# Four units of a gated recurrence issued singly within the last round of attention

**Profiler page.** The page is one execution under the profiler, slowest core; times in us unless marked ns, Lnnn a source line. Parts: engine busy times, 40 slices in busy tenths (PEclk is TensorE's granted clock), DMA queues, the critical chain, the costliest instruction groups (busy, mean ns, idle before and its releaser), DMA issues. The chain is left out here.

```text
span 1327.6 us, 34568 instructions
## 1 busy us (share of the span) xinstructions
PE 1221.5 (92%) x14200; PEld 977.9 (74%) x14200; DVE 879.4 (66%) x2063; ACT 630.5 (47%) x1177; POOL 331.2 (25%) x311
## 2 busy tenths in 40 slices
PE   3789999999998878379999999999999999999995
PEld 2466666767664433169999999999978888888883
DVE  6787888878764499877666666666554555555552
ACT  2377777777766679523333333333323333333331
POOL 1446465565441389800000000000010000000000
PEclk9799999999999989789999999999999999999995
DMA  9012232423121100049999999999800000000000
GB/s 354 1 50 97 90 127 73 137 81 121 50 66 65 64 0 0 0 146 397 397 391 363 359 371 363 372 364 363 317 3 18 11 19 10 19 11 19 11 19 18
DMA packets 82507, 190.40 MB, mean 143 GB/s; under 512 B 4144, under 2 KB 15536, under 8 KB 82096
## 3 DMA queue, kind: packets, MB, share of 16 engines
q1 hardware_dynamic: 82352, 188.21, 39.2%
HBM read 162.76 MB, written 25.17 MB: 142 GB/s over the span
## 5 line engine op out<-in xcount | busy, mean ns | idle before, releaser
L1301 ACT ACTIVATE g<-ph,b 128x256 f32<-128x256 f32 x256 | 121.6, 475 | 255.1 <-PE ph L1490 255.1
L615 DVE TENSOR_REDUCE mx<-pR 128x4 f32<-128x1024 f32 x128 | 156.4, 1225 | 65.6 <-PE pR L793 64.0
L1707 DVE STREAM_TRANSPOSE preT<-pr 128x64 f32<-128x64 f32 x256 | 64.0, 250 | 163.7 <-PE pr L1602 163.4
L1682 ACT ACTIVATE hs<-preT 128x32 f32<-128x32 f32 x256 | 58.7, 229 | 210.6 <-DVE preT L1707 210.6
L1410 DVE CAST ghi<-g 128x256 fp32r<-128x256 f32 x256 | 74.8, 292 | 124.9 <-ACT g L1301 124.7
L1488 PE MATMUL ph<-xhi,w 128*128 128x256 f32 x512 | 145.9, 285 | 6.7 <-DMA w<-weight_halves 6.7
L1506 PE MATMUL py<-ghi,w 128*128 128x256 f32 x512 | 145.4, 284 | 0.5 <-DVE glo L1412 0.5
L1489 PE MATMUL ph<-xlo,w 128*128 128x256 f32 x512 | 145.7, 285 | 0.0
L1490 PE MATMUL ph<-xhi,w 128*128 128x256 f32 x512 | 145.6, 284 | 0.0
L1507 PE MATMUL py<-glo,w 128*128 128x256 f32 x512 | 144.9, 283 | 0.0
L1508 PE MATMUL py<-ghi,w 128*128 128x256 f32 x512 | 144.9, 283 | 0.0
(11 more groups left out here) (217 smaller groups left out, 2940.3 us busy)
## 6 DMA issues: line engine op xcount, KB each, us to landing
w<-weight_halves SPq DMA_DIRECT2D x132, 1024.0 KB, 8.0
weight_halves<-wparts SPq DMA_DIRECT2D x40, 512.0 KB, 3.9
modw<-in_ew SPq DMA_DIRECT2D x32, 256.0 KB, 4.5
xn<-in_x_tok SPq DMA_DIRECT2D x4, 1024.0 KB, 12.3
XT<-in_x_dm SPq DMA_DIRECT2D x2, 2048.0 KB, 13.8
out_dm<-raw SPq DMA_DIRECT2D x16, 256.0 KB, 2.0
modw<-in_sw SPq DMA_DIRECT2D x8, 256.0 KB, 4.2
raw<-in_sw SPq DMA_DIRECT2D x2, 1024.0 KB, 6.2
```

The lines of the kernel that those rows point to most:

```text
L615: nc.vector.reduce_max(mx[:, :, 2 * j:2 * j + 2].rearrange("p t s -> p s t"), pR[k][:].rearrange("p s (t k) -> p s t k", t=TC), AX.X).then ...
L1301: nc.scalar.activation(g[:, t % RING], ph[t % RING][:, 0:T], ACT.Gelu_apprx_tanh, bias=b1[:, n, f:f + 1]).then_inc(gelu_done, 1)
```

**Old kernel.**

| what | us |
|---|---|
| time, median of 3 runs (lowest to highest) | 1328.88 (1326.4 to 1329.46) |
| the profiled execution: its own time | 1329.37 |
| its span in the trace | 1327.6 |
| VectorE busy, whole span | 879.4 (66%) |
| ScalarE busy, whole span | 630.5 (47%) |
| from 472 to 562 us (90 us): VectorE busy | 85.97 |
| from 472 to 562 us: GpSimd busy | 82.37 |
| from 472 to 562 us: ScalarE busy | 70.77 |
| from 472 to 562 us: TensorE busy | 63.52 |

**Computes.**

```python
x = x + _L0_cond_ref(...)   # attention with 16 heads; its output times a gate, added to x
x = x + _L1_cond_ref(...)   # the gated recurrence below
x = x + _L2_cond_ref(...)   # mixture of experts, top 2 of 4, and a shared expert
x = x + _L3_cond_ref(...)   # recurrent layer, tanh(x Wx + h Wh + b)

def _L1_cond_ref(input_seq, initial_hidden, W_f, b_f, W_i, b_i, W_h, b_h):
    EPS = 1e-08
    forget_gate = jax.nn.sigmoid(jnp.einsum('bsd,hd->bsh', input_seq, W_f) + b_f)
    input_gate = jax.nn.sigmoid(jnp.einsum('bsd,hd->bsh', input_seq, W_i) + b_i)
    gate_sum = forget_gate + input_gate + EPS
    forget_norm = forget_gate / gate_sum
    input_norm = input_gate / gate_sum
    candidate = jnp.einsum('bsd,hd->bsh', input_seq, W_h) + b_h
    new_info = input_norm * candidate
    log_ret = jnp.log(forget_norm + EPS)
    log_cumprod = jnp.cumsum(log_ret, axis=1)
    ...
    scaling = jnp.exp(log_cumprod[:, -1:, :] - padded[:, :-1, :])
    hidden = jnp.cumsum(scaling * new_info, axis=1)
    hidden = hidden + jnp.exp(log_cumprod) * initial_hidden[:, None, :]
    return hidden
```

**Modification.** Four units instead of two (EARLY_UNITS) share the first set of PSUM banks and are issued within the last round of attention, five as to the products and gates. The generators that gave out a unit's work in fixed pieces become functions for single operations, and the last round of each engine's list is written out with them. The attention's fills of the three rotating banks get new numbers in that round. new_info is written in place, over the candidate's product in its bank, where it had a buffer of its own; the product of the next unit in that bank therefore waits for the last product (hid_ready) where it waited for new_info (new_ready). From unit 5 on, each engine's list has one fixed order per unit.

```diff
--- before.py
+++ after.py
...
 QUADS = HEADS // 4
-LAST = [(B - 1, "scores", 0), (B - 1, "scores", 1), (B - 1, "scores", 2), (B - 1, "scores", 3), (B - 1, "norm_rows", 0),
-        (B - 1, "scores", 4), (B - 1, "scores", 5), (B - 1, "scores", 6), (B - 1, "out_rows", 0), (B - 1, "scores", 7),
-        (B - 1, "project", 0), (B, "norm_rows", 0), (B, "out_rows", 0), (B, "project", 0)]
+LAST = [(B - 1, "scores", 0, 1), (B - 1, "scores", 1, 0), (B - 1, "norm_rows", 0, 0), (B - 1, "scores", 2, 1),
+        (B - 1, "scores", 3, 0), (B - 1, "out_rows", 0, 1), (B - 1, "project", 0, 1), (B - 1, "scores", 4, 0),
+        (B - 1, "scores", 5, 1), (B - 1, "scores", 6, 0), (B - 1, "scores", 7, 1), (B, "norm_rows", 0, 1),
+        (B, "out_rows", 0, 1), (B, "project", 0, 1)]
...
-    for n, key in enumerate(LAST):
-        FILLED[key] = n % 2, count[n % 2]
-        count[n % 2] += 1
+    for r, kind, j, k in LAST:
+        FILLED[r, kind, j] = k, count[k]
+        count[k] += 1
...
+            rec.add_gates(4)
+            rec.add_hidden(1)
+            rec.add_from_first(2)
+            rec.add_hidden(2)
+            for n in range(4, B):
+                if n + 1 < B:
+                    rec.add_gates(n + 1)
+                rec.normalise_input(n)
+                rec.normalise_forget(n)
+                rec.add_from_first(n - 1)
+                rec.add_hidden(n - 1)
+            rec.add_from_first(B - 1)
+            rec.add_hidden(B - 1)
...
             def last():
-                r, rec = B - 1, rec_act(act)
+                r = B - 1
+                nc.scalar.preload_act_table_set("sigmoid_and_others")
+                rec.open_input(act, 0)
+                rec.open_forget(act, 0)
+                nc.scalar.preload_act_table_set("natural_log_exp_and_others")
+                rec.logarithm(act, 0)
+                save(r - 1, QUADS - 1)
+                rec.seed(act, 0)
                 exponential(r, 0)
                 exponential(r, 1)
-                save(r - 1, QUADS - 1)
-                next(rec)
+                nc.scalar.preload_act_table_set("sigmoid_and_others")
+                rec.open_forget(act, 1)
+                rec.open_input(act, 1)
+                rec.keep(act, 0)
+                nc.scalar.preload_act_table_set("natural_log_exp_and_others")
+                rec.logarithm(act, 1)
+                rec.seed(act, 1)
                 exponential(r, 2)
+                nc.scalar.preload_act_table_set("sigmoid_and_others")
+                rec.open_forget(act, 2)
+                copy_oT(r)
+                save(r, 0)
+                rec.keep(act, 1)
+                rec.open_input(act, 2)
+                nc.scalar.preload_act_table_set("natural_log_exp_and_others")
                 exponential(r, 3)
-                save(r, 0)
+                rec.logarithm(act, 2)
+                rec.seed(act, 2)
...
+                nc.scalar.preload_act_table_set("sigmoid_and_others")
+                rec.open_forget(act, 4)
                 save(r, 3)
-                next(rec)
+                rec.keep(act, 3)
+                rec.open_input(act, 4)
+                nc.scalar.preload_act_table_set("natural_log_exp_and_others")
+                rec.logarithm(act, 4)
+                rec.seed(act, 4)
                 copy_oT(r + 1)
-                for _ in rec:
-                    pass
+                nc.scalar.preload_act_table_set("sigmoid_and_others")
+                for n in range(4, B):
+                    if n + 1 < B:
+                        rec.open_input(act, n + 1)
+                        rec.open_forget(act, n + 1)
+                        nc.scalar.preload_act_table_set("natural_log_exp_and_others")
+                        rec.logarithm(act, n + 1)
+                        rec.seed(act, n + 1)
+                    if n + 2 < B:
+                        nc.scalar.preload_act_table_set("sigmoid_and_others")
+                    rec.keep(act, n)
...
             def last():
-                r, rec = B - 1, rec_dve(dve)
+                r = B - 1
+                rec.constants(dve, False)
+                rec.invert(dve, 0)
+                rec.new_info(dve, 0)
                 divide(r)
-                next(rec)
-                next(rec)
-                next(rec)
+                rec.invert(dve, 1)
+                rec.scan_sums(dve, 0)
+                rec.scan_after(dve, 0)
+                rec.scan_first(dve, 0)
+                rec.last_product(dve, 0)
                 add_projection(r)
...
+                rec.last_product(dve, 3)
                 add_projection(r + 1)
-                for _ in rec:
-                    pass
+                for n in range(4, B):
+                    if n == LATE_ZEROS:
+                        rec.constants(dve, True)
+                    rec.new_info(dve, n)
+                    if n + 1 < B:
+                        rec.invert(dve, n + 1)
+                    rec.scan_sums(dve, n)
+                    rec.scan_after(dve, n)
+                    rec.scan_first(dve, n)
+                    rec.last_product(dve, n)
...
             def last():
-                r, rec = B - 1, rec_pe(pe)
+                r = B - 1
+                rec.product(pe, 0, "i")
+                rec.product(pe, 0, "f")
+                values(r - 1, QUADS - 1)
                 weights(r, 0)
-                next(rec)
+                rec.product(pe, 0, "h")
                 weights(r, 1)
-                values(r - 1, QUADS - 1)
-                next(rec)
+                rec.product(pe, 1, "f")
...
-                next(rec)
-                next(rec)
+                rec.product(pe, 4, "f")
+                values(r, 3)
+                rec.product(pe, 4, "i")
                 rows_of_o(r + 1)
-                next(rec)
+                rec.product(pe, 3, "h")
                 out_rows(r + 1)
                 project(r + 1)
-                for _ in rec:
-                    pass
+                rec.product(pe, 4, "h")
+                for n in range(5, B):
+                    for g in "ifh":
+                        rec.product(pe, n, g)
...
-EARLY_UNITS = 2
+EARLY_UNITS = 4
+LATE_ZEROS = 4
...
-    early_pn = sq[:].rearrange("p g e -> p (g e)")[:, 0:N]
-    banks = [{1: pA[:], 0: pR[2][:, 0], 2: pR[2][:, 1]}, {1: pR[0][:, 0], 0: pR[0][:, 1], 2: pO[:]}]
-    late_pn, late_zeros = pR[1][:, 1], pR[1][:, 0, 0:T]
...
-                    if g == 1:
-                        pe.wait_ge(inverse, m + 1)
-                    elif g == 0:
-                        pe.wait_ge(gates, 2 * m + 2)
-                    else:
-                        pe.wait_ge(new_ready, m + 1)
...
-        def new_info(n):
-            u, q = n % 2, n % 2
-            dve.wait_ge(products, n + 1)
-            dve.wait_ge(normed, 2 * n + 1)
-            if n > 0:
-                dve.wait_ge(hid_ready, n)
-            nc.vector.scalar_tensor_tensor(out=early_pn if n < E else late_pn, in0=bank(n, 2), scalar=vec("b_h", u, u + 1),
-                                           in1=ig[:, q], op0=ALU.add, op1=ALU.mult).then_inc(new_ready, 1)
...
+    def product(pe, n, g):
+        p, u = n // 2, n % 2
+        m = max((m for m in range(n) if which(m) == which(n)), default=None)
+        if n == 0 and g == "i":
+            pe.wait_ge(env["later_loaded"], 16)
+        if u == 0 and g == "i":
+            att["await_projected"](pe, 2 * p + 1)
+        if g == "i":
+            if m is not None:
+                pe.wait_ge(inverse, m + 1)
+            elif n == 0:
...
+        elif g == "f":
+            if m is not None:
+                pe.wait_ge(forget_open, m + 1)
+            else:
+                pe.wait_ge(free[2 if n == 0 else 0], TOTAL_FILLS[2 if n == 0 else 0])
+        else:
+            if m is not None:
+                pe.wait_ge(hid_ready, m + 1)
+            elif n == 0:
+                pe.wait_ge(free[2], TOTAL_FILLS[2])
+            else:
+                pe.wait_ge(att["oraw_ready"], QUADS * B)
+        at = "fih".index(g) * D + u * P
+        for c in range(DC):
+            i = nc.tensor.matmul(bank(n, g), wfih[:, c, at:at + P], XT[:, c, 2 * p:2 * p + 2], start=(c == 0), stop=(c == DC - 1))
+        i.then_inc({"i": i_products, "f": f_products, "h": h_products}[g], 1)
...
+    def new_info(dve, n):
+        u, q = n % 2, n % 2
+        dve.wait_ge(h_products, n + 1)
+        dve.wait_ge(in_normed, n + 1)
+        nc.vector.scalar_tensor_tensor(out=bank(n, "h"), in0=bank(n, "h"), scalar=vec("b_h", u, u + 1), in1=ig[:, q],
+                                       op0=ALU.add, op1=ALU.mult).then_inc(new_ready, 1)
+
+    def scan_sums(dve, n):
+        pn, q = bank(n, "h"), n % 2
+        dve.wait_ge(kept, n + 1)
+        dve.wait_ge(new_ready, n + 1)
+        for j in range(2):
+            nc.vector.tensor_tensor_scan(half(pn, j), half(pn, j), half(keep[:, q], j), 0.0, ALU.add, ALU.mult).then_inc(sums_ready, 1)
+
+    def scan_after(dve, n):
+        q = n % 2
+        dve.wait_ge(kept, n + 1)
```

(278 more changed lines are left out.)

49 lines of the change are left out of this document (removed).

**Estimate beforehand.** VectorE bound the later units before; after the change a loop through TensorE, ScalarE and VectorE would. 1328.9 - 13.5 (earlier start) + 12 (slower units) + 5 (lower clock) gives about 1333 us, range 1322 to 1346.

**After the run.** Change in run time: +0.95%.

The changed kernel took 1341.51 us (median of 4 runs, 1338.45 to 1342.38); the kernel before, run beside it, 1328.36 us. The ratio is 1.0095, 95% interval 1.0077 to 1.0113: slower by about 13 us. The traced execution of the change spans 1336.7 us, that of before 1327.6.

A forecast was written before the change was run, and what follows sets the result against it.

The forecast's parts named there:

- VectorE bounds the later units before the change, at 6.4 us each: Units remaining after the last attention round, kernel before: VectorE sets the pace, 6.4 us a unit with hardly a gap.
- A ring of 15.3 us for two units, 12 us lost over ten: Units 4 to 14: in-place new_info closes a loop through TensorE, ScalarE and VectorE, 7.6 us a unit; loses 12 us.
- The lower clock adds some 5 us, if some units fall to it: Later units: TensorE idles some 2.2 us a unit against 0.99; some units at the lower clock cost 5 us in all.
- Unit 4's last product 13.5 us earlier: Last attention round, ScalarE busiest: unit 4's last product ends near 477.5 us instead of 491.04, a gain of about 13.5.
- The sum: Whole kernel: 1328.9 - 13.5 + 12 + 5, about 1333 us; chance of slower 0.62.
- The way to the other side: Later units: the loop has more slack, VectorE keeps 6.4 us, the earlier start remains: 1315 us; chance of faster 0.2.

**Why the prediction was right in its direction and too low in its size.**

The main cause: writing new_info over the candidate's product makes TensorE wait for the last product of the unit two before, with the next unit's gates in line behind that wait. Those gates hold up, in the lists of ScalarE and GpSimd, what the waiting unit itself needs for its last product: a ring through all engines, once around for two units. Each pair of the later units took 17 us instead of 12.8, which is 20.6 us over the ten units from unit 4's last product to unit 14's, against 8.5 us won in the last round. With a buffer of its own for new_info the changed kernel took 1318.85 us, and with the buffer in place but the next unit's gates put first 1316.19 us, against 1341.51 us. The forecast was 1333 us, in a range from 1322 to 1346. Step by step:

- *VectorE bounds the later units before the change, at 6.4 us each.* Right: it worked 85.97 of 90 us, and it comes back to 6.41 us a unit with a buffer of its own for new_info, and to 6.32 with the gates' products put first.
- *A ring of 15.3 us for two units, 12 us lost over ten.* Right in its size. With the clock held up by four useless matmuls in each long wait a pair took 15.30 us, and the ten units lost 12.3 us (76.4 beside 64.05). The forecast led the ring through ScalarE, from the forget gate to keep; in the trace of the change VectorE's wait of 4.2 to 4.3 us in each pair is put down to GpSimd's normalising. That the sum held all the same is partly luck: both ways reach the first scan within 0.05 us of each other (in one pair keep ended at 492.75 us and VectorE was ready at 492.78).
- *The lower clock adds some 5 us, if some units fall to it.* The mechanism was right, the term mis-sized: it is 8.3 us (84.67 us for the ten units, beside 76.4 with the useless matmuls), as each pair pays it. The forecast spread the idle time evenly, 2.2 us in each unit. It gathers in one wait of 4.7 us for two units, and after each of the five the granted clock was 0.50 to 0.53. The Trainium skill has such a case in "TensorE: Matmul & The Clock Gate", section "HAM oscillation — how this bites in real kernels": matmuls that wait for data in every tile of a loop start every tile cold. This trace agrees: 3.53 to 3.68 us for the first product of each pair, 1.88 to 2.01 us for the one after it. The price stood in the trace of before too, where a candidate's product behind a wait of 5.69 us took 3.78 us instead of 1.98; five times that excess is 9 us, an estimate near the 8.3 measured:

```profile
472.77 3.78 PE L1028 MATMUL pO<-XT,wfih_sb 128*128 128x512 f32 x4 [5.69 <-DVE pR L1126]
```

- *Unit 4's last product 13.5 us earlier.* This term was mis-sized most: 10.8 us in the traces, 2.4 of them from before the last round, so 8.45 us. The forecast walked along the lists with undisturbed durations and took ScalarE for the busiest engine; TensorE was busier, 55.65 us beside 50.53 of the 69.04 us up to unit 4's last product. In the trace of the change a pair of scans just ahead of the last division took 3.29 us, beside 1.36 in the later units; TensorE waited 4.14 us for that division; and after this wait the projection took 3.75 us instead of 1.97 and the next product 3.14 instead of 1.88, at a granted clock of 0.50 and 0.59. The excess of the three is 5.0 us, the size of what is missing. By the rows it reached unit 4 in full: VectorE then waited 8.54 us for unit 4's normalised input gate, which stood in GpSimd's list behind the sum of unit 5's gates, and these in TensorE's list behind the slow products. This is read from the trace, no run took it apart.
- *The sum.* -8.45 + 12.3 + 8.3 - 0.2 is +11.9 us where the forecast's terms give +3.5 (-13.5 + 12 + 5, so 1332.4 us, said as about 1333); the medians differ by 13.2 us. The two wrong sizes pointed the same way.
- *The way to the other side, 1315 us if the ring had more slack.* The ring had none, but the time was a good estimate of the last round's worth: the two kernels in which the ring was cut, by a buffer of its own and by the order of the products, took 1318.85 and 1316.19 us.

The lines of that shortfall, from the timelines of the change, first VectorE (L1250 the scans, L698 the division's product, L1225 new_info of unit 4), then TensorE:

```profile
454.53 3.29 DVE L1250 TENSOR_TENSOR_SCAN xn<-xn,small 128x256 f32<-128x256 f32 x2
...
458.10 0.69 DVE L698 TENSOR_TENSOR o<-pR,rden 128x512 f32<-128x512 f32 x1
...
473.89 0.76 DVE L1225 SCALAR_TENSOR_TENSOR pO<-pO,small,xn 128x512 f32<-128x512 f32 x1 [8.54 <-POOL xn L1178]
```

```profile
458.94 0.63 PE L940 MATMUL pR<-ident,o 128*128 128x128 f32 x4 [4.14 <-DVE o L698]
460.29 3.75 PE L949 MATMUL pR<-oT,wout 128*128 128x256 f32 x8 [0.72 <-ACT oT L490]
463.83 3.14 PE L1134 MATMUL pO<-XT,wfih_sb 128*128 128x512 f32 x4
```

**What to carry to other kernels.**

A buffer that is saved by writing in place lengthens the time for which the producer's bank is held. Ask what stands behind the producer in its in-order list, and follow the ring once around: if the sum of its parts, divided by the units it spans, is more than the bounding engine's step, the ring sets the pace; here it was 15.3 us at full clock for two units, 7.65 us each, against 6.4. Here the cheap cure was the order, not the buffer: with the independent products put ahead of the one that waits, the in-place kernel took 1316.19 us, no more than with a buffer of its own (1318.85 us).

Where a ring makes TensorE wait, count the clock too: the first product after a wait of 4.7 us took nearly twice its time (3.53 to 3.68 us), and it stood on the ring.

**What the runs showed of the hardware that was not expected.**

- Four useless matmuls in each of TensorE's long waits, 3.6 us of work that no one reads, took 11.7 us off the changed kernel's median (1329.78 beside 1341.51 us); 8.3 us of that are traced to the ten units with the waits.
- The idle time of the ring did not spread over its two units: the program settled into one unit of 6.3 us without a gap and one of 10.5 to 10.7 us.
- In the last round of the changed kernel, five pairs of VectorE's scans with both inputs in SBUF took 2.29 to 3.29 us beside GpSimd, whose operations there took up to 1.71 us instead of 1.27; the other three such pairs, with GpSimd idle for about half of the time or longer, took 1.27 to 1.38; with the zeros in PSUM, in the later units, they took 1.24 to 1.36 us although GpSimd worked beside them. The Trainium skill, "SBUF — State Buffer", section "SBUF: two separate sides", says that such a VectorE operation and a GpSimd operation that reads SBUF share one pair of ports and that one blocks the other. The trace agrees in kind; no run here moved the zeros alone.
